# A token-mixing and attention block in one kernel: the next group's first norm, shift, mix and product moved into the late attention steps

## The diff under test

- `turn_input(r + 1)` (8 transposes) goes from step 16 of `part_two` to step 13; `norm(0, r + 1)` on ScalarE goes from steps 10 to 13 to steps 4 to 7.
- ScalarE's affine step for group r + 1 goes into step 14; VectorE's shift and first mix go into steps 14 (half 0) and 15 (half 1); the product with `w1` goes into step 16, the head variance product from step 16 to step 17, behind the first key product. All of this only where a next group exists, so after the last group they are left out.
- On ScalarE the copy `probs(14)` goes ahead of `half_out(r, 1)`.
- In `part_one` the two first spreads of v go ahead of the Wfv product, and VectorE does `recur(0)` ahead of `mixed(0)` and `recur(1)` ahead of `mixed(1)`.
- The loop over groups 2 and 3 is written out on all five engines.

```diff
+        AFF, SHIFTED, FIRST = 14, {14: 0, 15: 1}, 16
+        TURN, VARY = 13,17
...
-            with sp.Fori(2, G) as g:            # and the same on the other four engines
+            for g in range(2, G):
...
 ScalarE, part_two
+                    if r is not None and r + 1 < G and t == AFF:
+                        first_shift_input(r + 1)
-                    if r is not None and 10 <= t < 10 + NT:
-                        if t == 10:
+                    if r is not None and 4 <= t < 4 + NT:
+                        if t == 4:
                             act.wait_ge(p_vr, r * NST + 8)
-                        norm(0, r + 1, xn, xt, [t - 10])
+                        norm(0, r + 1, xn, xt, [t - 4])
+                if a is not None:
+                    probs(a, NST - 2)
                 if r is not None:
                     half_out(r, 1)
                 if a is not None:
-                    for t in range(NST - 2, NST):
-                        probs(a, t)
+                    probs(a, NST - 1)
...
 ScalarE, new function
+            def first_shift_input(a):
+                act.wait_ge(d_xm0, a * 2)
+                act.wait_ge(q_xm, a * 6)
+                act.wait_ge(d_xm, a * 4)
+                act.wait_ge(p_vr, a * NST)
+                affine(0, a, xs, XA)
...
 VectorE, new function, called for a == 0 in part_one and in part_two
+            def first_shift(a, h):
+                if h == 0:
+                    dve.wait_ge(p_vr, a * NST)
+                    state_row(0, a, xs, 1)
+                    dve.wait_ge(p_us, a)
+                    dve.wait_ge(a_w, a * 2)
+                shift(0, a, h, sx, xs)
+                mix(0, a, h, xmx[:, h, :, :], sx, xs, "maa_x", d_xm0)
...
 VectorE, part_one
-                if c is not None:
-                    mixed(0)
                 if a is not None:
                     dve.wait_ge(a_k, a * 2 + 2)
                     recur(a, 0)
                 if c is not None:
+                    mixed(0)
+                if a is not None:
+                    recur(a, 1)
+                if c is not None:
                     mixed(1)
                 if a is not None:
-                    recur(a, 1)
                     recur(a, 2)
...
 VectorE, part_two, after maxima(a, t)
+                    if r is not None and r + 1 < G and t in SHIFTED:
+                        first_shift(r + 1, SHIFTED[t])
...
 TensorE, new function
+            def first_product(a):
+                pe.wait_ge(d_xm0, a * 2 + 2)
+                pe.wait_ge(a_xs[0], a * 2 + 2)
+                if a == 0:
+                    pe.wait_ge(ld_wm, 16)
+                channels(b(H1[0], "time"), lambda kh: W("w1", kh, 0, P), lambda kh: xmx[:, kh, :, :], p_h1)
+                channels(as_time(bank[H1[1]][0:DM, :]), lambda kh: W("w1", kh, P, DM), lambda kh: xmx[:, kh, :, :], p_h1)
...
 TensorE, part_one
+                if a is not None:
+                    spread(a, 0)
+                    spread(a, 1)
+                if c is not None:
                     pe.wait_ge(a_kk, c * 2 + 2)
                     for i in range(2):
                         tokens(FVB[i], ..., "Wfv", p_fv)
-                        if a is not None:
-                            spread(a, i)
...
 TensorE, part_two
-                        if t == NST:
-                            head_variance(r)
-                            turn_input(r + 1)
-                        else:
+                        if t > NST:
                             keys(r, t - NST - 1, a)
...
+                    if r is not None and t == TURN and r + 1 < G:
+                        turn_input(r + 1)
+                    if r is not None and t == FIRST and r + 1 < G:
+                        first_product(r + 1)
+                    if r is not None and t == VARY:
+                        head_variance(r)
```

More of the change, by code:

```diff
@@ L406, in _ @@
             part_two(1, 0)
-            with pool.Fori(2, G) as g:
+            for g in range(2, G):
                 part_one(g, g - 1, g - 2)
@@ L511, in part_one @@
             def part_one(a, c, f):
-                if a is not None:
[L514 to L518, removed]
+                if a == 0:
+                    first_shift_input(a)
                 if f is not None:
@@ L627, in _ @@
             part_two(1, 0)
-            with act.Fori(2, G) as g:
+            for g in range(2, G):
                 part_one(g, g - 1, g - 2)
@@ L763, in min_c @@
             def min_c(g):
-                return G * 16 if isinstance(g, int) else (g + 2) * 16
+                return min(G, g + 2) * 16
+            def first_shift(a, h):
[6 more added lines that the diff above has]
+                mix(0, a, h, xmx[:, h, :, :], sx, xs, "maa_x", d_xm0)
             def head_variance(c):
@@ L786, in part_one @@
             def part_one(a, c, f):
[L788 to L792, removed]
+                if a == 0:
                     for h in range(2):
-                        shift(0, a, h, sx, xs)
-                        mix(0, a, h, xmx[:, h, :, :], sx, xs, "maa_x", d_xm0)
+                        first_shift(a, h)
                 if c is not None:
@@ L936, in _ @@
             part_two(1, 0)
-            with dve.Fori(2, G) as g:
+            for g in range(2, G):
                 part_one(g, g - 1, g - 2)
@@ L1119, in part_one @@
                     turn_output(f)
[L1120 to L1126, removed]
+                if a == 0:
+                    first_product(a)
                 if f is not None:
@@ L1185, in part_one @@
                         tokens(FVB[i], tok(cb[:, :, :, :].rearrange("p h b l -> p h (b l)"), i), "Wfv", p_fv)
-                        if a is not None:
-                            spread(a, i)
                 if a is not None:
-                    if c is None:
-                        spread(a, 0)
-                        spread(a, 1)
                     pe.wait_ge(a_k, a * 2 + 2)
@@ L1254, in _ @@
             part_two(1, 0)
-            with pe.Fori(2, G) as g:
+            for g in range(2, G):
                 part_one(g, g - 1, g - 2)
```

## The program it belongs to

```
xa  = layernorm(x, ln1_w, ln1_b)
sx  = previous token of xa - xa                      # first token: state row 1
xxx = tanh((xa + sx * maa_x) @ maa_w1)               # the "first mix" and "first product"
xxx = einsum('blfd,fde->blfe', xxx.reshape(b, l, 5, 32), maa_w2)
xk, xw, xv, xr, xg = xa + sx * (maa_stack + xxx)     # five mixes
w = exp(-exp(time_decay + tanh(xw @ td_w1) @ td_w2))
r, k, v, g = xr @ Wr.T, xk @ Wk.T, xv @ Wv.T, silu(xg @ Wg.T)
a_t = k_t v_t^T;  out_t = r_t (u a_t + s);  s = a_t + w_t s     # per head, over the 64 tokens
x1 = x + (groupnorm(out) * gn_w + gn_b) * g @ Wo.T
xc = layernorm(x1);  xk2, xr2 = mixes of xc with its shift
y  = x1 + sigmoid(xr2 @ Wfr.T) * (relu(xk2 @ Wfk.T) ** 2 @ Wfv.T)
q, K, V = y @ Wq + bq, ctx @ Wk + bk, ctx @ Wv + bv   # 32 query heads, 8 key heads
attn = softmax(q K / sqrt(8) + mask)
out  = layernorm(attn V @ Wo + bo + y) * gamma + beta
```

## Where the time went without the edit

| | |
|---|---|
| time, median of 3 runs | 603.05 us (600.54 to 604.78) |
| profiled execution | 599.35 us, span of its records 597.5 us |
| TensorE matmul busy | 472.3 us (79%), granted clock 0.914 |
| VectorE busy | 421.4 us (71%) |
| GpSimd busy | 252.9 us (42%) |
| ScalarE busy | 231.3 us (39%) |
| chain that ended last | PE 32%, issue 25%, DVE 20%, POOL 13%, ACT 5% |

### Profiler output for the unedited kernel

How to read it: one execution, slowest core, us unless ns; L and a number is a source line. 1 busy time by engine, 2 the same in 40 slices (tenths; PEclk the granted TensorE clock), 3 DMA queues, 4 the chain that set the end, 5 groups by cost and what they waited for, 6 DMA issues and landing times.

```text
span 597.5 us, 7097 instructions
## 1 busy us (share of the span) xinstructions
PE 472.3 (79%) x2168; PEld 292.8 (49%) x2168; DVE 421.4 (71%) x764; ACT 231.3 (39%) x405; POOL 252.9 (42%) x256
## 2 busy tenths in 40 slices
PE   1696564899877979989778879799689877678973
PEld 0223112345426757536346766346257755347962
DVE  3446985884999955984999928966999827327741
ACT  3023022336244454256514436074433532464531
POOL 1043642052556640247756620456766500264442
PEclk9979765989989999989989989999989989699986
DMA  9402000201000010102100010112000001000000
GB/s 322 148 1 53 1 5 0 70 2 53 0 1 0 2 59 1 35 9 78 38 0 2 1 58 0 35 35 88 0 0 0 0 18 36 1 35 2 0 2 35
DMA packets 9356, 18.30 MB, mean 31 GB/s; under 512 B 1328, under 2 KB 5744, under 8 KB 9328
## 3 DMA queue, kind: packets, MB, share of 16 engines
q1 hardware_dynamic: 8240, 14.56, 7.6%
q10 hardware_dynamic: 1088, 3.41, 1.5%
HBM read 12.72 MB, written 2.10 MB: 25 GB/s over the span
## 4 chain that ended last, share of the span: by engine, by line
PE 32%; issue 25%; DVE 20%; POOL 13%; ACT 5%; DMA 1%; POOLq 1%; DVEq 0%; SPq 0%; ACTq 0%
PE bank L964 11%; POOL xm L355 6%; POOL SA L349 5%; PE bank L974 5%; DVE SA L706 3%; DVE SA L701 3%; PE bank L957 3%; PE bank L1169 3%; PE bank L1052 2%; DVE tj L686 2%; PE bank L985 2%; DVE xm L735 1%; PE bank L1162 1%; DVE xmx L862 1%; PE bank L1012 1%
## 5 line engine op out<-in xcount | busy, mean ns | idle before, releaser
L349 POOL TENSOR_TENSOR SA<-SA,rT 128x512 f32<-128x512 f32 x64 | 91.8, 1442 | 66.7 <-DVE SA L706 60.1
L706 DVE TENSOR_TENSOR_SCAN SA<-wS,SA 128x512 f32<-128x512 f32 x64 | 94.0, 1469 | 2.5
L355 POOL TENSOR_TENSOR xm<-xm,nmx 128x512 f32<-128x512 f32 x64 | 66.7, 1043 | 48.6 <-DVE nmx L740 45.0
L964 PE MATMUL bank<-xm,Wt 128*128 128x512 f32 (+1 forms) x144 | 72.5, 633 | 7.4 <-DVE tj L686 5.5
L471 ACT ACTIVATE xm<-xm 128x512 f32<-128x512 f32 x64 | 40.4, 631 | 91.2 <-POOL xm L355 90.8
L1052 PE MATMUL bank<-Vd,xm 128*128 128x18 f32 x512 | 66.0, 263 | 11.7 <-DVE On L749 11.7
L1052 PEld LDWEIGHTS bank<-Vd,xm 128*128 128x128 f32 x512 | 63.9, 196 | 21.9 <-issue 21.2
L333 POOL TENSOR_TENSOR xm<-tj,xs 128x512 f32<-128x512 f32 x24 | 27.8, 1178 | 107.2 <-DVE tj L686 85.9
L1027 PE MATMUL bank<-kd,qd 128*128 128x256 f32 x256 | 70.7, 401 | 2.8 <-ACT qd L590 2.8
L735 DVE TENSOR_TENSOR xm<-bank,mt 128x512 f32<-128x512 f32 x64 | 43.5, 679 | 21.5 <-PE bank L1027 21.1
L1027 PEld LDWEIGHTS bank<-kd,qd 128*128 128x128 f32 x256 | 47.3, 197 | 8.9 <-ACT qd L590 4.0
(11 more groups left out here) (126 smaller groups left out, 753.7 us busy)
## 6 DMA issues: line engine op xcount, KB each, us to landing
xt<-x SPq DMA_DIRECT2D x5, 512.0 KB, 3.6
ct<-ctxT SPq DMA_DIRECT2D x4, 512.0 KB, 3.4
hid<-x SPq DMA_DIRECT2D x4, 512.0 KB, 3.4
Wt<-wpack ACTq DMA_DIRECT2D x1, 1856.0 KB, 12.5
out<-x SPq DMA_DIRECT2D x3, 512.0 KB, 2.6
Wt<-wpack ACTq DMA_DIRECT2D x1, 1024.0 KB, 7.8
mt<-mask SPq DMA_DIRECT2D x8, 128.0 KB, 2.6
xn<-sx SPq DMA_DIRECT2D x8, 128.0 KB, 3.0
```

The lines of the kernel that those rows point to most:

```text
L349: eng.tensor_tensor(at, at, rT[:, (t // Q) % 2, :, :], MUL).then_inc(q_pr, 1)
L355: eng.tensor_tensor(dx[:, t % 2, :, :], sc[:, t % 2, :, :], nmx[:, t % 3, :].unsqueeze(2).to_broadcast([P, 8, L]), ADD).then_inc(q_dx, 1)
L706: eng.tensor_tensor_scan(at.rearrange(fl), wS[:, h, :, :].rearrange(fl), at.rearrange(fl), 0.0, MUL, ADD).then_inc(d_sc, 1)
L964: i = mm(o, lhs(kh), rhs(kh), start=(kh == 0), stop=(kh == 1))
```

## Forecast, written ahead of the run

Between two groups the kernel was taken as bound by a serial tail on TensorE, then VectorE. Gains 5 + 4 + 3 + 1 + 1 = 14 us at best, taken as 12: 603 - 12 = 591 us, range 583 to 600.

## On the chip

The edit cost 0.64% of the run time.

The changed kernel took 605.81 us (median; 602.72 to 610.13) against 601.70 us before (20 runs of each), a ratio of 1.0064 with a 95% interval of 1.0044 to 1.0084. It is slower by about 4 us; forecast were 12 us of gain.

A forecast was written before the change was run, and what follows sets the result against it.

The forecast's parts named there:

- Behind groups 1 and 2: Boundaries behind these groups: steps end 4 to 6 us later against about 8 us off the tail; 1.5 us gained each.
- The wait inside step 14: VectorE waits for an affine step behind the exp that needs its own maximum: about 2.5 us idle.
- Behind group 0: Boundary without attention to disturb: transposes, affine and mixes overlap with the end of the recurrence, about 4 us gained.
- Behind the last group: Last boundary: transposes fall away (1.90 us) and a key product fills the 3.02 us stall, about 5 us gained.
- The transposes in step 13: Behind groups 1 and 2, the transposes push the scores of step 14 by up to 1.97 us.
- The first spreads of v ahead of the Wfv product: VectorE starts the recurrence inside its 7.48 us wait, limited by DMA: 0 to 1 us per group, 1 in all.
- The written-out loop: Loop over groups 2 and 3 gives up branches and register waits: about 1 us gained.
- The rival named as the strongest: Step 14's stall and delayed last maximum cost some 6 us at each of two boundaries: 607 us; slower had chance 0.07.
- Its second half: The later variance holds back the head roots, so that little of the remaining gain survives; no separate size given.

## Review

### Why the prediction was wrong

The changed kernel took 605.8 us where 591 us had been forecast, in a range of 583 to 600, and slower had been given 7%. The main cause of the loss is the placing of the next group's affine step, shift and first mix inside the last attention steps, behind groups 1 and 2. With these and the w1 product put back and all the rest of the change kept, the kernel took 589.4 us: 2.3% faster than before (interval 1.7 to 2.8%) and 16.4 us faster than the changed one. With the product alone put back it took 602.3 us. So affine step, shift and mix in the steps cost 12.9 of the 16.4 us, and the early product 3.5 (counted in this order; the parts do not simply add). Every other part together was worth 12 us.

- **Behind groups 1 and 2, forecast 1.5 us gained each, measured 5.7 and 4.8 us lost** (5.0 and 4.1 by a mark ahead of the recurrence's first product, which had been moved too). This is the step that failed. The wait inside step 14 was seen and rightly sized (about 2.5 us forecast, 2.56 measured), and the steps end only 3.1 us later, less than the 4 to 6 forecast. What was wrong is the other side: 8 us (3 of VectorE's shifts and mixes, 3 of TensorE's wait, 2 of transposes) were booked as taken from the tail. From the last maximum to the keys' copies it was 17.6 us before. The 5 us of wait and transposes did come: with shift, mix and product put back it was 12.1 us. But the 3 us of VectorE's work were no gain on top: with affine step, shift and mix in the steps it was 13.8 us, and with the product there too 17.1. Taken out of the place ahead of the keys' copies, they now stood ahead of the last divides; each values product waits for the divide before it, so TensorE idled 2.28 and 2.22 us, and the last divide came 13.7 us behind the last maximum, and 16.9 with the product, in place of 8.9. The product, 3.8 us at full clock and 5.27 here, stands ahead of the last keys and values; the sum had no term for it.
- **The clock, for which the sum had no term either.** Behind the first idle time it is 0.51 for 7 us where before it was 0.60 for 4 us; later in the dense part another product met a lower stretch (Wo, 6.13 us against 3.72). The changed kernel and the one of 589.4 us do the same 2160 products, and TensorE is busy for 485.1 and 476.7 us: as an estimate from these two, slower products are at most some 8 us of the loss. The 589.4 us kernel does not owe its own gain to the clock, whose mean is 0.908 there and 0.914 before.
- **Behind group 0, forecast 4 us gained, measured 3.5 us lost** (2.8 by the mark ahead of the recurrence). The overlap was counted, the product was not. It took 6.65 us, most of it at half clock, and a key product 1.98 us, both ahead of the variance, and VectorE stood idle 9.26 us for the variance. With the product alone put back, this boundary took 54.6 us in place of 59.5 (56.0 before). Here the early shift and mix are a gain: with them put back too it took 58.2 us.
- **Behind the last group, transposes gone and TensorE's 3 us wait filled: forecast 5 us, measured 3.7.** From the last maximum to the keys' copies the gain was 5.2 us (14.2 to 9.0); 1.6 us went again in the dense part.
- **One wait or several.** Without VectorE's wait in step 14 alone (the affine step ahead of the exp) the kernel took 603.1 us, 2.8 us less and not clearly apart from the changed one; the wait for which the prediction had braced itself is the smaller part. TensorE's idle time of 2.22 us was still there in that run and in the one with the product put back, and what stood next paid for it: 6.66 us for the product in the one, 3.76 us in place of 1.96 for a key product in the other.
- **The transposes in step 13 were feared for up to 1.97 us of delay.** They took 1.07 us, and the maximum of step 14 came 0.7 us later (3.02 us after the one before it in place of 2.32 us). They stand there in the 589.4 us kernel too.
- **The first spreads of v ahead of the Wfv product: forecast 1 us, measured about 2.5 us** in three recurrence stages, counted from the feed-forward's tanh (180.1 to 177.6 us). Counted from `sq<-oc,bank` it would be 4.5 us, but that mark moved. The DMA was no limit: VectorE's first recurrence product started behind an idle time of 6.15 us, as soon as the spread was done, where the wait had lasted 7.48 us. This is read from the traces; no run had the spreads alone.
- **The written-out loop: forecast 1 us, for which no row stood, measured nothing** (ratio 1.0025, interval 0.9991 to 1.0060).
- **The rival named as the strongest, 607 us,** was the right side and nearly the right time, in part by luck. It had the delayed steps at some 6 us at each of two boundaries; the last maximum came 3.1 us later, and the rest of the loss lay behind it, in parts that the rival did not name. Its second half does not hold: with the variance moved ahead of product and keys the kernel took 607.7 us, no faster.

Open stays how much of the 16 us is the clock alone. With idle time filled by products that compute nothing the clock stayed up and the product took 3.8 us in place of 5.27, but the kernel took 603.7 us, since the filling itself took 4.5 us where 2.2 were idle. Nor did any run have only the second half of shift and mix, that of step 15, put back.

### What to carry to other kernels

Work pulled into a pipelined step has to be placed on every engine by what its inputs need within that step, and by what it now stands ahead of. An affine step put behind an exp, for a consumer that makes that exp's own input, sends that consumer round three engines (2.56 us here). Worse here was the other side: 1.4 us of VectorE work put ahead of a divide for which TensorE waits. When a piece is moved, write it down twice, as taken from one place and as added to the other, with the full duration of its product; and ask whether the work taken out was what the tail waited for. And before filling a tail, ask what TensorE does in the microseconds ahead of it: the same key product took 1.96 us in one kernel and 3.76 us behind 2.22 us of idle time in another. One change need not suit all boundaries: the early shift gained 3.7 us where no attention steps ran and lost 7 to 8 us where they did.

### What the runs showed of the hardware that was not expected

- TensorE stood idle for 2.28 us, worked for 1.5 us and stood idle for 2.22 us. The granted clock fell to its lower level as the second idle time began, and the 7 us from there on showed 0.51. With the idle time filled the same stretch showed 1.00.
- VectorE's mix took 1.41 us where GpSimd's subtraction (1.42 us) ran at the same time, and 0.75 and 1.04 us where each ran alone.
